# A perceiver block: more FFN weights resident, rows turned by VectorE, statistics by small matmuls, and a tail without GpSimd's power

## The diff under test

- **Slots.** The small buffers shrink from 2000 to 696 columns (row parameters, `ident`, a 128-wide `ones`, `before`, `shift` go or move), and SBUF is taken to 57048 columns, with the scratch for dynamic DMAs set to 1024. That makes 55 slots: 51 resident pieces, 13 through the ring. Loads of a piece: 64 + 3 x 13 = 103.
- **Order of loads.** 16 slots are free from the start; the gate weights move to the end of the slots (`R_ACT` is 42), and their loads are mixed with ring loads 4 to 7. On TensorE the eight gate products stand one by one behind `d1` pieces 14, 16, ... 28 of step 0. The `bc_w` blocks come behind ring loads 4, 5, 8 and 12 of the last step.
- **Rows turned by VectorE.** The host orders the weights' rows so that a 32 x 32 block transpose is enough: VectorE transposes each result from PSUM (`turn_hid`, `add_turned`). TensorE's transposes and ScalarE's copies of the hidden layer in the FFN go. The rows are kept turned (`stay`), and the heads of the row blocks are in the plain order (`K_ORDER` goes).
- **Statistics.** Sums over features by four 32-column matmuls with ones (`sum_features`), of the rows and of their squares, instead of `bn_stats`, a 128-column matmul and four `bn_aggr`.
- **Turn of step 0.** Two pieces in halves there instead of five (`SPLIT_0`).
- **Tail.** `out_gamma` and `out_beta` come as rows of 2 KB and are spread by TensorE into PSUM, beta on top of x2; the deviation is a square root by ScalarE and a reciprocal by VectorE; the bias of `bc` is loaded by four small DMAs late in the last step.

```diff
-SBUF_COLS = 53208
+DMA_SCRATCH = 1024
+SBUF_COLS = 57048
...
 SPLIT = 5
+SPLIT_0 = 2
...
-        R_FREE = 11
+        R_FREE = 16
...
-        R_ROWS = R_ACT + 8
+        R_ROWS = R_C + 2
         R_Z = R_ROWS + 1
         R_WQ = R_Z + 1
-        R_ZT = R_WQ + KD
+        R_ACT = R_WQ + KD
+        R_ZT = R_ACT + 8
         assert R_ZT == RES - 1
...
+        RING_BEHIND = R_WO + 5
+        GATE_FROM, GATE_EVERY = 14, 2
         IN_FLIGHT = 16
+        LATER_BEHIND = {4: 1, 5: 1, 8: 1, 12: 1}
...
+            for r in range(RING_BEHIND):
                 load_resident(r)
             for turn in range(RING):
                 load_through_ring(turn)
+            for r in range(RING_BEHIND, R_B):
+                load_resident(r)
             for k in range(KD):
                 sp.dma_start(gate_slot[k], gate_w[:, k]).then_inc(gate_in[k], 16)
-            for r in range(R_ACT, AHEAD):
-                load_resident(r)
-            r = AHEAD
-            for turn in range(RING, STREAMED):
+                if k % 2:
+                    load_through_ring(RING + k // 2)
+            r = R_B
+            for turn in range(RING + KD // 2, STREAMED):
                 while r < RES and resident[r] < through_ring[turn][1]:
                     load_resident(r)
...
+                for _ in range(LATER_BEHIND.get(turn - last_begins, 0)):
                     load_later()
...
-            sp.dma_start(x2_beta, out_beta[None].broadcast_to([P, D])).then_inc(beta_in, 16)
-            sp.dma_start(gamma, out_gamma[None].broadcast_to([P, D])).then_inc(gamma_in, 16)
+            sp.wait_ge(bc_row_zero, 1)
+            for j in range(QUARTERS):
+                sp.dma_start(bc_row[32 * j:32 * j + NB], bc_b[j:j + 1].broadcast_to([NB, W4])).then_inc(bc_row_in, 16)
+            for n in range(2):
+                h, at = slice(n * BANK, (n + 1) * BANK), slice(32 * n, 32 * n + 1)
+                sp.dma_start(gamma_row[at], out_gamma[None, h]).then_inc(gamma_in, 16)
+                sp.dma_start(beta_row[at], out_beta[None, h]).then_inc(beta_in, 16)
...
-            deviation(rstd)
+            nc.gpsimd.memset(eps, FFN_EPS).then_inc(eps_ready, 1)
...
-                    act.wait_ge(used, used_to(step, (i + 1) * PER - 1))
-                    if step or i:
-                        act.wait_ge(hid_full, CHUNKS * step + i)
-                    copy(hid, hid_bank(step, i)).then_inc(hid_ready, 1)
...
+            act.wait_ge(eps_ready, 1)
+            nc.scalar.activation(scratch, ones[:, 0:1], ACT.Sqrt)
             act.wait_ge(nm_ready, 1)
             nc.scalar.activation(junk, u, ACT.Square, bias=t_nm, scale=1.0, accum_out=t_ssd).then_inc(ssd_ready, 1)
+            act.wait_ge(ssd_ready, 1)
+            nc.scalar.activation(sd, t_ssd, ACT.Sqrt, bias=eps, scale=1.0 / D).then_inc(sd_ready, 1)
...
+                dve.wait_ge(st_full, n)
+                then(nc.vector.reduce_sum(to, shaped(stat_bank, m=KD, b=NB).rearrange("p m b -> p b m"), axis=AX.X))
+            def stats(n, less_mean):
+                sum_of_features(2 * n + 1, rows_sum)
+                then(ts(rows_mean, rows_sum, 1.0 / D, None, ALU.mult))
+                then(tt(less_mean, stay, along(rows_mean, KD), ALU.subtract))
+                tt(squares, less_mean, less_mean, ALU.mult).then_inc(st_in, 1)
+                sum_of_features(2 * n + 2, rows_sum)
+                return asked.one(ts(rows_veps, rows_sum, 1.0 / D, FFN_EPS, ALU.mult, ALU.add))
+            param = {n: turned_par[n] for n in TURNED_PARAMS if n != "d1_b"}
...
+            def turn_hid(step, i, part):
+                dve.wait_ge(used, used_to(step, (i + 1) * PER - 1))
+                then(nc.vector.transpose(hid, hid_bank(step, i)[:, part * W4:(part + 1) * W4]))
+                return slice(part * KD, (part + 1) * KD)
...
+                def add_turned(block, mine, banked):
+                    then(nc.vector.transpose(hid[:, block * P:(block + 1) * P], banked))
+                    then(tt(stay[:, mine, :], turned_rows[:, block * KD // 2:(block + 1) * KD // 2, :], stay[:, mine, :], ALU.add))
+                def rows_of_block(mine):
+                    if step == STEPS:
+                        ins = tt(rowsT[:, mine], stay[:, mine, :], along(centre, KD // 2), ALU.add)
+                    else:
+                        ins = tt(rowsT[:, mine], stay[:, mine, :], beside(param["pn_gamma"][:, mine], NB), ALU.mult)
+                    ins.then_inc(tT_ready, 1)
+                first, second = slice(0, KD // 2), slice(KD // 2, KD)
                 dve.wait_ge(dve_chain, chain.n)
                 dve.wait_ge(rows_half, step)
-                stt(tn[:, first], row_bank[:, first], less, before[:, first], ALU.subtract, ALU.add).then_inc(tn_ready, 1)
-                chain.one(stt(tn[:, second], row_bank[:, second], less, before[:, second], ALU.subtract, ALU.add))
-                rows_of_block(0)
+                add_turned(0, first, row_bank[:, 0:P])
+                rows_of_block(first)
+                add_turned(1, second, row_bank[:, P:W4])
                 dve.wait_ge(used, used_to(step - 1, HALVES - 1))
-                dve.wait_ge(dve_chain, chain.n)
...
+                add_turned(0, second, hid_bank(step - 1, 0)[:, 0:P])
+                rows_of_block(second)
...
-                    then(tt(shift, beside(d1_gamma[i], NB), along(rows_mean, HB), ALU.mult))
-                    dve.wait_ge(hid_full, CHUNKS * step + i + 1)
-                    then(tt(hidT[i], turned_bank(HB), shift, ALU.subtract))
+                    then(tt(hidT[i], beside(d1_gamma[i], NB), along(rows_mean, PER), ALU.mult))
+                    for part in range(2):
+                        m = turn_hid(step, i, part)
+                        then(tt(hidT[i][:, m, :], turned_rows, hidT[i][:, m, :], ALU.subtract))
                     dve.wait_ge(var_out, deviated)
-                    then(tt(hidT[i], hidT[i], along(rows_rstd, HB), ALU.mult))
+                    then(tt(hidT[i], hidT[i], along(rows_rstd, PER), ALU.mult))
                     tt(hidT[i], hidT[i], beside(d1_beta[i], NB), ALU.add).then_inc(hsum_ready, 1)
...
+            dve.wait_ge(bc_row_in, 16 * QUARTERS)
             dve.wait_ge(bc_full, 1)
-            tt(rows, row_bank, packed["bc_b"], ALU.add).then_inc(rows_ready, 1)
+            tt(rows, hid_bank(LAST, 1)[:, 0:W4], bc_row, ALU.add).then_inc(rows_ready, 1)
...
-            for j in range(QUARTERS):
-                dve.wait_ge(bb_full, j + 1)
-                gated = gt[:, j * W4:(j + 1) * W4]
-                chain.one(stt(gated, gated, 1.0, spread_banks[:, j, :], ALU.add, ALU.mult))
-            dve.wait_ge(dve_chain, chain.n)
+            dve.wait_ge(bb_full, QUARTERS)
+            gated = shaped(gt, j=QUARTERS, n=W4)
+            then(stt(gated, gated, 1.0, spread_banks, ALU.add, ALU.mult))
...
+            dve.wait_ge(gamma_spread, 1)
             stt(centred, u, t_nm, gamma, ALU.add, ALU.mult).then_inc(centred_ready, 1)
-            dve.wait_ge(ssd_ready, 1)
-            deviated = asked.one(ts(veps, t_ssd, 1.0 / D, FFN_EPS, ALU.mult, ALU.add))
+            dve.wait_ge(sd_ready, 1)
+            then(nc.vector.reciprocal(rstd, sd))
...
-            dve.wait_ge(x2b_ready, 1)
-            dve.wait_ge(var_out, deviated)
+            dve.wait_ge(beta_added, 1)
...
+            def sum_features(of):
+                for j in range(QUARTERS):
+                    last = nc.tensor.matmul(stat_bank[32 * j:32 * j + 32, :], ones, of.rearrange("p m b -> p (m b)"),
+                                            start=True, stop=True)
+                last.then_inc(st_full, 1)
...
+            def keep_busy():
+                nc.tensor.matmul(TURN[0:32, 0:W4], ones, hid, start=True, stop=True)
...
+            gate_behind = [GATE_FROM + GATE_EVERY * k for k in range(KD)]
...
+                split_from = HALVES - 1 - (SPLIT if step else SPLIT_0)
+                for h in range(split_from):
...
-                    if step and h == PER // 2 + 1:
-                        row_stats(step + 1)
+                    if step == 0 and h in gate_behind:
+                        gate_product(gate_behind.index(h))
+                    if step and h == PER // 2:
+                        sum_features(stay)
+                    if step and h == PER // 2 + 4:
+                        pe.wait_ge(st_in, 4 + step)
+                        sum_features(squares)
                     if step == 0 and h >= D2 + PER:
...
                 nc.tensor.matmul(spread_banks[:, j, :], spread[r], rows[r], start=True, stop=True).then_inc(bb_full, 1)
+            pe.wait_ge(gt_ready, 1)
+            pe.wait_ge(gamma_in, 32)
+            for n in range(2):
+                at = slice(32 * n, 32 * n + 1)
+                last = nc.tensor.matmul(gamma[:, n * BANK:(n + 1) * BANK], all_ones[at], gamma_row[at], start=True, stop=True)
+            last.then_inc(gamma_spread, 1)
+            pe.wait_ge(x2_copied, 1)
+            pe.wait_ge(beta_in, 32)
```

(4 more changed lines are left out.)

274 lines of the change are left out of this document (110 added, 164 removed).

## The program it belongs to

```python
def _layernorm(x): return (x - mean(x)) / sqrt(var(x) + 1e-5)

def _L0_xattn_ref(q, latent_kv, Wq, Wkv_expand, Wout):      # 16 heads of 64, causal over 257 keys
    scores = where(causal, (q @ Wq.T) @ k.T / 8, min)
    return (softmax(scores) @ v) @ Wout.T

def _L0_attn_ref(x, nu_log, theta_log, B_re, B_im, C_re, C_im, D):
    ...                                                     # linear recurrence over 32 tokens, 128 complex states
    return Re(C h) + D * x

def _L0_ffn_ref(x, ...):
    x_norm = layer_norm(x, in_gamma, in_beta)
    thought = x_norm[:, -1, :] @ agg_w + agg_b              # one row for each sequence
    for _ in range(4):
        t = layer_norm(thought, pn_gamma, pn_beta)
        t = gelu(t @ d1_w + d1_b)                           # 1024 -> 4096
        thought = thought + (t @ d2_w + d2_b)               # 4096 -> 1024
    broadcast = (thought @ bc_w + bc_b)[:, None, :]
    gate = sigmoid(x @ gate_w + gate_b)
    return layer_norm(x + gate * broadcast, out_gamma, out_beta)

def reference(x, ctx_512, ...):
    x = x + _L0_xattn_ref(_layernorm(x), ctx_512, ...)
    x = x + _L0_attn_ref(_layernorm(x), ...)
    return x + _L0_ffn_ref(x, ...)
```

## The kernel as it stood

| | us |
|---|---|
| three timed runs, median (lowest to highest) | 305.3 (304.29 to 305.51) |
| profiled execution, span of its slowest core (2), first to last instruction | 300.3 |
| spans of the eight cores in that execution | 293.0 to 300.3 |
| TensorE busy / VectorE / ScalarE / GpSimd, of 300.3 | 239.7 / 62.0 / 23.1 / 25.4 |
| moved by DMA | 89.71 MB, mean 299 GB/s |

### Profiler output for the unedited kernel

How to read it: one execution, slowest core, us unless ns; L and a number is a source line. 1 busy time by engine, 2 the same in 40 slices (tenths; PEclk the granted TensorE clock), 3 DMA queues, 4 the chain that set the end, 5 groups by cost and what they waited for, 6 DMA issues and landing times.

```text
span 300.3 us, 5539 instructions; the slowest of 8 cores (293.0 to 300.3 us)
## 1 busy us (share of the span) xinstructions
PE 239.7 (80%) x2476; PEld 110.7 (37%) x2476; DVE 62.0 (21%) x212; ACT 23.1 (8%) x43; POOL 25.4 (8%) x40
## 2 busy tenths in 40 slices
PE   6899749988467049999878699998998896997560
PEld 2898334354143024323322232345233441243320
DVE  3064540146442200000000021100310021100135
ACT  1140300002010000001000000100011000030001
POOL 8100003051010100000000001000100001100030
PEclk9799968999967559999999979999999999799895
DMA  6999999999999999998999988999899989999931
GB/s 195 314 339 336 324 351 352 328 357 312 323 333 336 322 328 325 334 311 286 300 304 345 339 268 274 253 308 289 288 287 297 302 264 308 300 244 339 340 119 71
DMA packets 22959, 89.71 MB, mean 299 GB/s; under 512 B 2948, under 2 KB 3076, under 8 KB 20888
## 3 DMA queue, kind: packets, MB, share of 16 engines
q1 hardware_dynamic: 22644, 89.36, 91.6%
q10 hardware_dynamic: 292, 0.01, 0.1%
HBM read 88.83 MB, written 0.52 MB: 298 GB/s over the span
## 4 chain that ended last, share of the span: by engine, by line
DMA 40%; PE 36%; SPq 20%; issue 2%; POOL 1%; DVE 0%; DVEq 0%; POOLq 0%
DMA mem<-in_ffn_w_dram 26%; SPq L311 16%; PE ps L959 13%; PE ps L941 8%; DMA mem<-in_gate_w_dram 6%; PE ps L919 5%; DMA mem<-in_out_beta_dram 5%; PE ps L796 5%; SPq L318 3%; DMA mem<-in_WkT_dram 3%; PE ps L786 2%; PE ps L763 2%; SPq L299 1%; POOL mem L432 1%; PE ps L772 1%
## 5 line engine op out<-in xcount | busy, mean ns | idle before, releaser
L941 PE MATMUL ps<-mem 128*4 128x256 f32 (+1 forms) x1216 | 63.8, 351 | 15.5 <-DMA mem<-in_ffn_w_dram 15.2
L959 PE MATMUL ps<-mem 128*4 128x512 f32 (+1 forms) x512 | 61.7, 602 | 3.3 <-DMA mem<-in_ffn_w_dram 3.3
L941 PEld LDWEIGHTS ps<-mem 128*4 128x4 f32 x1216 | 29.5, 88 | 48.9 <-DMA mem<-in_ffn_w_dram 28.5
L959 PEld LDWEIGHTS ps<-mem 128*4 128x4 f32 (+1 forms) x512 | 13.5, 87 | 40.4 <-issue 30.0
L438 ACT ACTIVATE mem<-ps 128x512 f32<-128x512 f32 (+1 forms) x19 | 11.6, 618 | 193.2 <-PE ps L959 140.8
L772 PE MATMUL ps<-mem 128*128 128x256 f32 (+1 forms) x54 | 24.3, 563 | 2.4 <-POOL mem L370 1.6
L394 POOL TENSOR_TENSOR mem<-mem 128x1 f32<-128x1 f32 (+1 forms) x10 | 7.8, 785 | 205.2 <-DVE mem L651 162.9
L919 PE MATMUL ps<-mem 128*128 128x512 f32 x32 | 15.4, 644 | 11.2 <-DMA mem<-in_gate_w_dram 11.2
L844 PE MATMUL ps<-mem 128*128 128x512 f32 x32 | 15.9, 662 | 0.8 <-DVE mem L601 0.8
L711 DVE SCALAR_TENSOR_TENSOR mem<-ps,mem 128x128 f32<-128x128 f32 x4 | 1.3, 336 | 67.5 <-PE ps L941 67.5
L763 PE MATMUL ps<-mem 128*128 128x128 f32 x68 | 13.7, 325 | 1.4 <-DVE mem L537 0.7
(11 more groups left out here) (141 smaller groups left out, 131.2 us busy)
## 6 DMA issues: line engine op xcount, KB each, us to landing
mem<-in_ffn_w_dram SPq DMA_DIRECT2D x118, 512.0 KB, 8.2
mem<-in_WqT_dram SPq DMA_DIRECT2D x4, 1024.0 KB, 14.6
mem<-in_WoT_dram SPq DMA_DIRECT2D x4, 1024.0 KB, 27.7
mem<-in_agg_w_dram SPq DMA_DIRECT2D x4, 1024.0 KB, 22.7
mem<-in_gate_w_dram SPq DMA_DIRECT2D x8, 512.0 KB, 19.3
mem<-in_bc_w_dram SPq DMA_DIRECT2D x8, 512.0 KB, 9.1
mem<-in_WkT_dram SPq DMA_DIRECT2D x1, 1024.0 KB, 7.8
mem<-in_WvT_dram SPq DMA_DIRECT2D x1, 1024.0 KB, 21.7
```

The lines of the kernel that those rows point to most:

```text
L941: last = nc.tensor.matmul(out[32 * n:32 * n + NB, :], hidT[i][:, at // QUARTERS, at % QUARTERS, :], piece_of(step, h)[:, n * W4 + cols.sta ...
L959: last = nc.tensor.matmul(hid_bank(step, i)[32 * j:32 * j + through, :], tT[:, k % 2, k // 2, 0:through], piece_of(step, h)[:, j % 2 * H4: ...
```

## Timing with the edit

Change in run time: -7.5%.

| | before | after |
|---|---|---|
| timed runs, median (lowest to highest) | 305.4 us (304.29 to 306.25) | 283.77 us (281.04 to 284.88) |
| ratio after / before, 95% interval | | 0.9255 (0.9164 to 0.9347) |
| profiled execution: span of the slowest core | 300.3 (core 2) | 278.9 (core 6) |
| spans of the eight cores | 293.0 to 300.3 | 275.5 to 278.9 |
| first `d1` of step 1, mean of the cores | 177.4 | 176.0 |

The account below looks back on a forecast made before the run. Weights were taken to bound step 0, TensorE interrupted by ring loads the steps 1 to 3. From a 300.3 us span, -3.2 (step 0), -22.0 (steps) and -1.6 (tail) give 273.5, plus 5.0: 278.5 us, range 273 to 286.

Parts of the forecast that it names:

- the forecast's own case: Whole kernel: the prediction's main case, 275 to 282 us, chance 0.66.
- its signs: 80 MB read; DMA share not under 0.9, 120-160 us; step 1 at 172-176; steps 27.5-29; bc_w 257-261; tail without GpSimd.
- Steps 1 and 2: FFN steps 1 to 3: 27.8 us each on TensorE, 84.9 us with waits for 106.9, -22.0 us.
- The turn of a step: Between FFN steps: VectorE's transpose, add and multiplication take 0.78 us, covered by second halves; 0.1 us counted.
- 0.5 us of waits: FFN steps 1 to 3: TensorE's waits for weights, 0.5 us a step, 1.5 us in all.
- rival 1: FFN steps to last bc_w block: the weights bound them after all, 281 to 285 us in all; chance 0.20.
- Step 0: Up to 177.3 us: filled hole 2.0 us and shorter end 1.2 us, together -3.2 us.
- the hole: Step 0, 138 to 144 us: filling the DMA's 2.2 us hole at the gate weights gains 2.0 us.
- the shorter end: End of step 0: last wait to step 1 takes 1.6 us instead of 2.8, gaining 1.2 us.
- rival 4: FFN steps: TensorE stays at 1.2 GHz, a step takes 55 us, 360 us in all; chance 0.02.
- Tail: After the steps: fewer bc_w waits -1.3 us, deviation without GpSimd's power -0.3 us, together -1.6 us.
- Rival 3: Step 0: gate products between column-group pieces make it late, 281 to 283 us in all; chance 0.04.

Follow-up runs that it names:

- the repeat: The changed kernel run once more with nothing changed, on the first chip: 281.59 us (280.98 to 282.21).

## Looking back

### Why the forecast was right, and where it missed

**The number** lies in the range because the range took in the rivals; the forecast's own case, 275 to 282 us, is missed by 1.8 us. Of its signs, the bytes (79.90 MB), a DMA share of at least 0.98 between 120 and 160 us and a tail without GpSimd came. Step 1 at 177.15 us on the slowest core, a last step of 30.0 to 32.4 us and the `bc_w` product at 261.5 to 264.6 us lie outside what it named.

**What bounds which stretch** was read rightly: step 0 by its bytes (half of the gate weights less: 6.9 us earlier), the steps by the ring before the change (46 pieces back: 14.1 us more in the steps).

**Steps 1 and 2: nearly.** Forecast 28.3 us a step with waits, 27.8 on TensorE; measured 28.1 on every core in step 2, without a wait. The turn of a step costs TensorE nothing. Timeline of core 6, the answer to the earlier trace rows:

```profile
205.31 0.32 DVE L704 STREAM_TRANSPOSE mem<-ps 128x128 f32<-128x128 f32 x1 [10.98 <-PE ps L947]
205.66 0.18 DVE L705 TENSOR_TENSOR mem<-mem 128x16 f32<-128x16 f32 x1
205.87 0.17 DVE L712 TENSOR_TENSOR mem<-mem 128x16 f32<-128x16 f32 x1
```

The rows are ready at 206.04, 0.73 us after VectorE started (forecast 0.78), and `d1` follows at 206.19. The transpose of 128 columns from PSUM takes 0.32 us (taken: 0.30, nearer to the upper bound, as argued). Of the 0.5 us of waits a step that the sum held, the steps 1 and 2 had none; TensorE itself takes 0.3 us more than its 27.8.

**Step 3: a term that was too small.** The 0.5 us of waits was taken for the last step too; measured are 1.9 to 4.3 us over 28.1. Step 3 and `bc_w` together have 17 loads of 0.524 MB, 8.9 MB, in some 32 us, beside what is already on its way (up to four ring loads, 2.1 MB). The prediction had this arithmetic in rival 1 ("23.6 MB, 82 us, just under TensorE's 83.4"), but over all three steps. The steps 1 and 2 can't lend their spare DMA time to the third, because a slot is free only once its piece is used: share 0.72 and 0.81 there, 1.00 and 1.01 here. Priced by itself, the last stretch needs more bytes than the DMA brings in its time: that is rival 1, true in one step of three. The result lies in its 281 to 285 us, but by luck: the last step brings 1.9 us of the miss on core 6, and 3.05 us come from step 0.

**Step 0: -1.4 us on the mean of the cores instead of -3.2.** Two terms failed: the hole gave 0.6 us of its 2.0, the shorter end 0.9 of its 1.2.

- *The hole* (taken: 2.0 us). It was filled. Windows of core 2 after the change:

```profile
10.00:130.00 120.00, 99.84 (x710) 53.02 (x709) 37.56 (x125) 11.60 (x22) 11.19 (x8) 0.85 1.00 327
130.00:140.00 10.00, 10.00 (x104) 3.60 (x102) 1.58 (x8) 0.26 (x1) 0.00 (x0) 1.00 1.00 341
140.00:150.00 10.00, 6.15 (x64) 0.99 (x56) 0.00 (x0) 0.00 (x0) 0.00 (x0) 0.76 1.00 335
150.00:170.00 20.00, 14.96 (x130) 5.13 (x130) 0.00 (x0) 0.00 (x0) 0.00 (x0) 0.87 1.00 335
```

The same windows of the kernel before give 333 GB/s in 10 to 130 us and 296 in 130 to 150. So 130 to 150 brings 0.84 MB more, and 10 to 130 brings 0.72 MB less at the same share of 1.00. Over the eight cores it is +0.90 and -0.50 MB, and +0.42 MB by 170 us, which at 330 GB/s would be 1.3 us. The landings show less: on the mean of the cores the last piece of step 0 lands at 174.3 us for 175.0 before, and step 1's own first piece at 175.9 for 176.5, 0.6 us earlier. Nearly half of the 0.50 MB is lost in the one window from 10 to 20 us, where the order of the first loads changed (302 for 324 GB/s). The rest of that stretch is 0.8% slower than before in this trace and level with it in the repeat of another chip, so it may belong to the execution. The end of step 0 is slower in all of them: in 160 to 170 us the cores read 345 GB/s on the mean before, 344 in the run with the gate block, and 314 to 330 in the traces of all other versions, at a share of 0.98 to 1.01. Where the DMA had a hole, it was faster afterwards, so filling the hole gives less than its size. Why isn't settled.

- *The shorter end* (taken: 1.2 us). On core 6 it came as forecast: 1.49 us from the last landing at 175.66 to `d1` at 177.15, forecast 1.6. But on six of the eight cores step 1 starts 0.04 to 0.05 us behind a landing: step 1's own first piece comes through the ring, 1.3 to 2.0 us behind step 0's last one. The forecast counted 64 pieces ahead of step 1; with such a short turn it is the 65th that decides. And the 2.8 us before were read on core 2, at 1.2 GHz. Before the change, in 174 to 176 us, a core that began step 1 within 0.5 us of its 65th landing (core 5) and one that began 1.7 us behind it (core 7):

```profile
174.00:176.00 2.00, 1.56 (x45) 1.20 (x49) 0.79 (x3) 0.00 (x0) 0.00 (x0) 1.00 0.97 373
174.00:176.00 2.00, 2.00 (x30) 1.00 (x32) 0.60 (x2) 0.00 (x0) 0.00 (x0) 0.50 0.99 367
```

  The cores 2, 4, 6 and 7 stood at 0.50, 1.2 GHz, for 2 us at the end of step 0 and began step 1 1.6 to 1.7 us behind the 65th landing; the cores 0, 1, 3 and 5, at 1.00, 0.04 to 0.5 us behind it. After the change all eight are at 1.00 there and begin 0.04 to 0.2 us behind it. That is 0.9 us less before step 1 on the mean, the larger part of the 1.4 us. The run without busy matmuls tells the turn from the clock: all its cores are at 0.50 there, and yet begin step 1 1.7 to 1.9 us behind step 0's last landing (2.9 to 3.0 on the four cores at 0.50 before) and 0.04 to 0.4 us behind the 65th. So the shorter turn is worth its 1.2 us on a core at 1.2 GHz, as forecast, and next to nothing on a core at 2.4 GHz, where the 65th landing decides in both kernels; the run with five halves agrees. The forecast booked for every core what four of eight had to gain.

**Step 1 on two cores: 0.9 us that wasn't in the sum.** It goes with a granted clock of 0.81 from 188 to 192 us on the cores 6 and 7, after 10 us of full TensorE at 1.00. That is not the 0.50 of rival 4, and its cause stays open. Rival 4's cause exists too, in the repeat: core 6 is at 0.50 in 176 to 178 us, after waits for pieces, and its step 1 takes 29.8 us, 1.7 us of the rival's 82. The run without busy matmuls shows that what TensorE does in step 0 decides this one.

**Tail: right in sum.** 14.4 us for 14.5. The timeline of core 6 answers to the earlier trace rows:

```profile
272.97 0.15 DVE L749 TENSOR_SCALAR mem<-mem 128x1 f32<-128x1 f32 x1
...
274.43 0.29 ACT L496 ACTIVATE mem<-mem 128x1 f32<-128x1 f32 x1
274.76 0.16 DVE L755 RECIPROCAL mem<-mem 128x1 f32<-128x1 f32 x1 [0.32 <-ACT mem L496]
274.96 1.41 DVE L760 SCALAR_TENSOR_TENSOR mem<-mem,ps 128x512 f32<-128x512 f32 x2
```

From 274.41, the end of the squares, to 274.96 the deviation takes 0.55 us (forecast 0.6). The product took 4.2 us, as forecast.

**Rival 3** (gate products between pieces): the idle time ahead of the weight loads is there, 0.86 us ahead of a gate product's and 0.76 ahead of the next `d1` piece's. It costs nothing that shows in step 1's begin, since step 0 waits for bytes and not for TensorE. The Trainium skill, TensorEngine Tiling (Array Packing), Key Properties, calls such a change a drain of the array; the trace agrees with the idle time. Putting the products in a block, to have fewer such changes, cost 14 us in another way.

**The rate.** The last step ran at a share of 1.00 with 306 to 318 GB/s, and step 0 at 327 to 341 over windows of 10 us and more. The Trainium skill, HBM Reference, Specifications (TRN2), gives about 358 GB/s for a core beside a streaming neighbour; an estimate by that, 8.9 MB in 24.9 us, would leave the last step without waits. The measurement is lower and decides.

### What to carry to other kernels

Where weights stream beside matmuls, count the bytes against the time for each stretch between two points at which slots come free, not over the whole loop: spare DMA time in an early step can't be spent on a late one. Before pricing what a filled hole or a shorter turn gives, name the transfer that ends the stretch and count the bytes up to it, the next stage's first piece among them. Before pricing a stretch from one core, look at the granted clock of all of them there: the end of step 0 was read on a core at 1.2 GHz, and four of the eight were at 2.4. And resident weights were what made the rest of this change visible: with 46 pieces, the same savings on TensorE gave 1.7 us in three steps.

### What the runs showed of the hardware that was not expected

- A hole of 3.9 MB in the DMA of step 0 cost 10.7 us, but filling one of 0.90 MB (2.7 us at 330 GB/s) gave 0.6 us. In 160 to 170 us the eight cores read 344 to 345 GB/s in the two kernels with a hole and 314 to 330 in the others, at a share of 0.98 to 1.01.
- A DMA share of 1.00 went with 306 to 318 GB/s in the last step and 327 to 341 in step 0. The share alone doesn't give the rate.
- A 128-column transpose out of PSUM takes VectorE 0.31 to 0.33 us, one of 256 columns 0.45: by these two, an estimate, 0.18 us and 1.05 ns a column.
- A ring load's way takes 6.0 us in the median before and after (4.1 to 19.8 on core 6 after), although the ring carries 13 pieces a step instead of 18. It got no shorter with fewer pieces; it is only waited for less.
- A granted clock of 0.81 occurs beside 0.50 and 1.00: on core 6 from 188 to 192 us, where a step of 28.1 us took 29.0.
